# Relation products of a dense adjacency build, shared between POOL and ACT

## The diff under test

The relation product of a group covered five windows in two halves, ten pieces of 125 columns, on POOL. Now POOL makes the pieces of windows 2 to 4 (750 elements a partition in place of 1250), and ACT the four pieces of windows 0 and 1, each as a copy with a scale for each partition. ACT does those of group n+1 between its PSUM copies of group n, after windows 0 and 1. TensorE and DVE wait for a new semaphore, `scaled`, beside `shared`. POOL writes two edge records in every group, not one or two in turn: 250 in the build instead of 188.

```diff
-    GROUPS, SLOTS, BANKS = NT // WN, 3, 5
+    GROUPS, SLOTS, BANKS, MINE = NT // WN, 3, 5, 2
 ...
 # vector, ahead of making `same`
                             v.wait_ge(shared, c * GROUPS + (g - 1))
+                            v.wait_ge(scaled, c * GROUPS + (g - 1))
 ...
 # gpsimd
-                    shape = [P, 2, WN, CELLS]
+                    shape = [P, 2, WN - MINE, CELLS]
 ...
-                    pool.tensor_tensor(cell[n % SLOTS][:, :, :, 1, :], same[:, n % 2, :, :, :],
-                                       weight[:, c % 2, :, g * WN:(g + 1) * WN].unsqueeze(3).to_broadcast(shape),
+                    pool.tensor_tensor(cell[n % SLOTS][:, :, MINE:, 1, :], same[:, n % 2, :, MINE:, :],
+                                       weight[:, c % 2, :, g * WN + MINE:(g + 1) * WN].unsqueeze(3).to_broadcast(shape),
                                        ALU.mult).then_inc(shared, 1)
-                    core.put_edges(pool, 2 - n % 2)
+                    core.put_edges(pool, 2)
 ...
 # tensor
                         if w == 0:
+                            pe.wait_ge(scaled, c * GROUPS + (g + 1))
                             pe.wait_ge(shared, c * GROUPS + (g + 1))
 ...
 # scalar
+                def weigh(s, n, g, w):
+                    for half in range(2):
+                        mul = act.activation(cell[n % SLOTS][:, half, w, 1, :], same[:, n % 2, half, w, :], ACT.Copy,
+                                             scale=weight[:, s, half, g * WN + w:g * WN + w + 1])
+                    if w == MINE - 1:
+                        mul.then_inc(scaled, 1)
 ...
+                            act.wait_ge(summed, c * NT + i + 1)
+                            act.copy(full[:, s, 0, :]...)
+                            act.copy(full[:, s, 1, ...]...).then_inc(moved, 1)
+                            if w < MINE and not last:
+                                if w == 0:
+                                    act.wait_ge(same_set, c * GROUPS + (g + 2))
+                                weigh(s if g + 1 < GROUPS else 1 - s, m * GROUPS + g + 1, (g + 1) % GROUPS, w)
```

More of the change, by code:

```diff
@@ L1832, in dense_build @@
         own = st.bank("own")[:, 0:2 * 3 * 2 * NT].rearrange("p (s f h w) -> p s f h w", s=2, f=3, h=2)
-        own_set, shared, same_set, ready, summed, moved = (
-            st.sem(n) for n in ("own_set", "shared", "same_set", "ready", "summed", "moved"))
+        own_set, shared, scaled, same_set, ready, summed, moved = (
+            st.sem(n) for n in ("own_set", "shared", "scaled", "same_set", "ready", "summed", "moved"))
         stored = [st.sem(f"stored{i}") for i in range(2)]
@@ L1906, in _ @@
             def _(act):
-                def body(c, s, m, q):
[L1908 to L1915, removed]
+                def weigh(s, n, g, w):
[4 more added lines that the diff above has]
+                        mul.then_inc(scaled, 1)
+                def body(c, s, m, q):
+                    for g in range(GROUPS):
+                        last = isinstance(c, int) and c == NT - 1 and g == GROUPS - 1
+                        for w in range(WN):
+                            i = g * WN + w
+                            if i == 0 and (not isinstance(c, int) or c >= 2):
+                                act.wait_ge(stored[s], (q * 3 + m // 2) * 32)
+                            act.wait_ge(summed, c * NT + i + 1)
+                            act.copy(full[:, s, 0, :].rearrange("p (l d) -> p l d", d=ET)[:, :, i * WN:(i + 1) * WN],
+                                     made[w][:, 0:CELLS].rearrange("p (d l) -> p l d", d=WN))
+                            act.copy(full[:, s, 1, i * CELLS:(i + 1) * CELLS], made[w][:, CELLS:2 * CELLS]
+                                     ).then_inc(moved, 1)
+                            if w < MINE and not last:
+                                if w == 0:
+                                    act.wait_ge(same_set, c * GROUPS + (g + 2))
+                                weigh(s if g + 1 < GROUPS else 1 - s, m * GROUPS + g + 1, (g + 1) % GROUPS, w)
+                act.wait_ge(same_set, 1)
+                for w in range(MINE):
+                    weigh(0, 0, 0, w)
                 chunks(act, body)
```

## The computation

```python
# relation attention: a softmax over the edges of a node
e = el[src] + er[dst] + rel_w[etype]
a = exp(e - e_max[dst]) / denom[dst]
out = segment_sum(a[:, None] * nfeat[src], dst)
# GCN, two steps
msgs = h[edge_src] * edge_weight[:, None]
agg  = segment_sum(msgs, edge_dst)
```

## Where the time went without the edit

| what | before |
|---|---|
| median time | 5683.84 us |
| profiled execution | 5689.51 us, span 5687.7 us |
| busy, whole span | PE 4306.7, DVE 3070.5, ACT 1797.7, POOL 4052.0 us |
| stretch 700 to 1100 us (inside the build), 400 us | PE 385.33, DVE 386.37, ACT 188.93, POOL 364.82 us busy; clock 1.00; DMA share 0.39 |
| copy into `weight`, L1851, 25 times | 175 ns shortest, 482 median, 1812 longest |
| ACT copy L1912 (with L1914 one of a pair) | 278 ns, 269 ns; 0.16 us from the start of the first to the start of the second |
| GCN stage, 4180 to 4360 us | DMA share 1.01, 384 GB/s; the packets of 117 records take 3.1% of the 16 engines |

### Profiler output for the unedited kernel

The page is one execution under the profiler, slowest core; times in us unless marked ns, Lnnn a source line. Parts: engine busy times, 40 slices in busy tenths (PEclk is TensorE's granted clock), DMA queues, the critical chain, the costliest instruction groups (busy, mean ns, idle before and its releaser), DMA issues. The chain is left out here.

```text
span 5687.7 us, 102374 instructions
## 1 busy us (share of the span) xinstructions
PE 4306.7 (76%) x38854; PEld 2883.3 (51%) x38854; DVE 3070.5 (54%) x6010; ACT 1797.7 (32%) x4764; POOL 4052.0 (71%) x3669
## 2 busy tenths in 40 slices
PE   1940899954888888846777777748867599999997
PEld 1940788842555555532222222236656366666665
DVE  4940899933666666622222222269911277777775
ACT  0000444432444444421111111112200255555553
POOL 0587799967777777757777777638865477777774
PEclk9975899967999999975555555558888599999998
DMA  2201244334555555532222232223377222222222
GB/s 71 34 5 33 100 143 155 138 89 112 136 139 138 138 138 137 137 54 53 53 60 58 53 65 53 51 74 115 104 272 300 47 59 60 69 59 65 64 60 58
DMA packets 339734, 532.45 MB, mean 94 GB/s; under 512 B 208656, under 2 KB 239438, under 8 KB 323096
## 3 DMA queue, kind: packets, MB, share of 16 engines
q1 hardware_dynamic: 209353, 312.02, 17.1%
q0 software_dynamic: 128512, 213.37, 16.5%
q10 hardware_dynamic: 1386, 0.58, 0.0%
HBM read 413.06 MB, written 112.00 MB: 92 GB/s over the span
## 5 line engine op out<-in xcount | busy, mean ns | idle before, releaser
L216 POOL DMA_INDIRECT edge_rows<-edge_rec,slot x825 | 1013.9, 1229 | 359.4 <-issue 302.3
L3363 POOL DMA_INDIRECT slot_far<-far_rows,slot_rec x882 | 851.6, 966 | 326.6 <-issue 268.0
L2661 POOL DMA_INDIRECT one_src_rows<-one_rows,win_src x882 | 859.9, 975 | 275.6 <-issue 268.6
L2361 POOL DMA_INDIRECT head_src_rows<-head_rows,win_src x882 | 839.8, 952 | 272.1 <-issue 256.7
L3547 DVE TENSOR_TENSOR slot_z<-slot_ps_rep,slot_hid 128x384 f32<-128x384 f32 x1176 | 573.2, 549 | 301.3 <-PE slot_ps_rep L3406 301.3
L1900 PE MATMUL dense_ps_made<-dense_cell,dense_row 128*128 128x250 f32 x2500 | 548.5, 378 | 24.5 <-POOL dense_cell L1883 15.2
L2381 PE MATMUL head_ps_m<-ident,head_src_rows 128*128 128x128 f32 x1764 | 356.3, 288 | 227.8 <-DMA head_src_rows<-head_rows,win_src 225.4
L1900 PEld LDWEIGHTS dense_ps_made<-dense_cell,dense_row 128*128 128x128 f32 x2500 | 469.1, 190 | 103.8 <-ACT dense_full L1914 36.0
L2512 DVE TENSOR_TENSOR head_pos<-head_ps_m,head_small 128x384 f32<-128x384 f32 x588 | 300.3, 552 | 362.9 <-ACT head_small L2460 344.0
L3416 PE MATMUL slot_ps_y<-slot_z,w_z 128*64 128x192 f32 x4704 | 448.5, 333 | 0.7 <-ACT slot_i L3486 0.7
L2680 PE MATMUL one_ps_m<-ident,one_src_rows 128*128 128x128 f32 x294 | 139.9, 476 | 363.9 <-DMA one_src_rows<-one_rows,win_src 363.9
(11 more groups left out here) (357 smaller groups left out, 9356.8 us busy)
## 6 DMA issues: line engine op xcount, KB each, us to landing
gcn_share<-dense_ew SPq DMA_DIRECT2D x50, 1562.5 KB, 16.1
dense_ew<-dense_full SPq DMA_DIRECT2D x25, 1562.5 KB, 5.6
dense_rel<-dense_full SPq DMA_DIRECT2D x25, 1562.5 KB, 9.6
soft_share<-dense_rel SPq DMA_DIRECT2D x25, 1562.5 KB, 7.0
head_rel_b<-win_rel SPq DMA_DIRECT2D x98, 288.0 KB
one_rel_b<-win_rel SPq DMA_DIRECT2D x98, 288.0 KB, 3.5
head_src_rows<-head_rows,win_src POOLq DMA_INDIRECT x882
one_src_rows<-one_rows,win_src POOLq DMA_INDIRECT x882
```

Source lines behind the costliest of these rows:

```text
L216: pool.indirect_dma_start(self.edge_rows, bass.IndirectOffsetOnAxis(ap=self.slot[:, t:t + 1], axis=0), self.edge_rec[:, t, :], None, bound ...
L2361: pool.indirect_dma_start(src_rows[:, s, t, :], None, rows, bass.IndirectOffsetOnAxis(ap=core.win_src[:, w, t:t + 1], axis=0)).then_inc(ro ...
L2661: pool.indirect_dma_start(src_rows[:, s, t, :], None, core.one_rows[t % GROUPS % 2], bass.IndirectOffsetOnAxis(ap=core.win_src[:, w, t:t + ...
L3363: pool.indirect_dma_start(far[:, s, t, :], None, core.far_rows, bass.IndirectOffsetOnAxis(ap=rec[:, w % RECS, t, 0:1], axis=0)).then_inc(r ...
```

## On the chip

Run time stayed within half a per cent, down by 0.37%.

The changed kernel takes 5661.77 us (median of 6 runs, 5659.2 to 5665.06) against 5682.98 us before (6 runs, 5679.61 to 5686.3). The ratio is 0.9963, 95% interval 0.995 to 0.9976, so 21.2 us less. The profiled execution of the kernel after has a span of 5662.5 us, that of the kernel before 5687.7 us, 25.2 us more. So the traces differ by 4 us more than the medians, and figures of stages are those of one trace each.

A forecast was written before the change was run, and what follows sets the result against it. VectorE and POOL were taken to bound the dense build about equally, DMA the GCN stage. Gains of 8 + 5.6 + 1.6 = 15 us, less about 1 us for new waits, gave 5670 us, range 5658 to 5681.

The forecast's parts named there:

- VectorE and POOL are level in the build, TensorE has slack: Dense build: POOL needs 4.5 us a group, VectorE starts a comparison every 4.36 us plus small copies, TensorE needs 4.2 us.
- at the bare VectorE rate nothing would be won: Dense build: POOL falls to 4.35 us a group, just below VectorE, whose unchanged operations alone would give no gain.
- The weight copy of VectorE is held up while a POOL product runs; the shorter product gives back half of 13 us: Dense build: copy averages 693 ns against 175 at its shortest; product 0.6 as long returns 7 us, plus 1 at stage end.
- Ten records in the tanh stage, 5.6 us on the path: Tanh stage: the last record ends at 4426.2, ScalarE at 4420.6; without these records 5.6 us is saved.
- Thirty-five records in the GCN stage are worth 1.6 us: GCN stage, bound by DMA: record packets take 3.1% of 180 us for 117, so 35 fewer save 1.6 us.
- Seventeen records in the last table stage are worth nothing: Last table stage: its stores end it, so taking away seventeen records saves nothing.
- About 1 us for the new waits: Whole kernel: the waits added by the change cost about 1 us, taken off the summed gain.
- The way to the other side, scaled copies that come late on ScalarE: Dense build: TensorE starts each group 0.3 us late, 37 us in all, giving 5706 us; slower had chance 0.07.

## Review

### Why the prediction was right, and where its terms were off

Forecast were 5670 us and a range of 5658 to 5681, faster by over 0.2% as the likeliest. Measured were 5661.77 us, 0.37% faster. The direction and the range held; the gain was 21.2 us where about 14 were forecast. The main cause is that POOL set the pace of the dense build: it needed 4.54 us a group, VectorE 4.43. Four tenths of the relation product left POOL for ScalarE, which shortened the build by 10.5 us, and the time won on POOL took up 62 edge records. Without them the GCN stage, bound by DMA, was 7.1 us shorter (5.6 of it the records', most of the rest a higher clock at its end) and the tanh stage, which had waited for POOL's records, 6.0 us. These are figures of one trace before and one after, which differ by 25.2 us. With the product shared and the records where they had been, the kernel was 8.8 us faster than the one before run beside it (5683.65 against 5692.41 us, interval of the ratio 0.9975 to 0.9994), and its build 12.5 us shorter; stages that the change does not touch differ by up to 3.8 us from trace to trace.

- *VectorE and POOL are level in the build, TensorE has slack; at the bare VectorE rate nothing would be won.* Nearly right, but the small difference that this passes over is what was won. POOL's products followed each other every 4.54 us before, and 0.11 us a group over VectorE's 4.43 makes 13 us in 125 groups. With the product left whole and one record a group POOL waited 89.3 us for VectorE and the build took 568.9 in place of 582.3 us, the floor that VectorE sets.
- *The weight copy of VectorE is held up while a POOL product runs; the shorter product gives back half of 13 us.* The hold-up is real: a copy that takes 0.175 us took up to 1.81 us and ended 0.06 us after the product. As a cost of its own it was read wrongly, and this is the step of the mechanism that failed. It was how a POOL that lagged held VectorE back: with the copy made as a sum with a zero in PSUM, which took 196 ns every time, and POOL's work unchanged, the build became only 3.3 us shorter and the kernel was the same (5690.21 against 5692.41 us, interval of the ratio 0.9985 to 1.0004), because POOL's products still followed each other every 4.51 us and VectorE waited for POOL at its comparison instead. The copy's excess went from 0.52 to 0.08 us a chunk because POOL caught up, not because its product was shorter: with the product at its whole length and one record a group the copy took 178 ns. The term was 8 us with the end of the stage, and measured 10.5. That it came this near, and not at nothing, is in part luck: the excess happened to add up to about what POOL lagged, and the half of it was taken for another reason.
- *Ten records in the tanh stage, 5.6 us on the path.* The path is right, and the stage became 6.0 us shorter, but that is a balance of two. Before, the next stage started 8.2 us after ScalarE was done, at about 1.2 us behind the landing of the last record and not behind its end on POOL; after, it started 1.2 us behind ScalarE: 7.0 us less. Against that ScalarE was done 1.1 us later in the stage, whose first matmuls had the lower clock after the change (0.51 against 0.97).
- *Thirty-five records in the GCN stage are worth 1.6 us, by the packet time of their queue.* This is the term that was mis-sized most: the stage became 7.1 us shorter, and 5.6 us of that are its loads'. The packets of the records take 3.1% of the DMA engines, but while they flow the engines move 383 GB/s, and 424 GB/s when they do not, at a DMA share of 1.01 in both. With no record at all the stage took 193.9 us in place of 213.7. Its loads alone took 211.1 us beside 130 records, 205.5 beside 95 and 190.2 beside none, which is 0.16 us a record in every step, 3 times its packet time (3.1% of 180 us over 117 records, 0.048 us). Most of the remaining 1.5 us is the clock: the last 153 matmuls of the stage, behind its loads, took 12.03 us at a granted clock of 1.00 in the changed kernel and 13.7 us at 0.90 with 130 records and with none. One trace shows the higher clock there, so this part is not to be counted on.
- *Seventeen records in the last table stage are worth nothing.* Nearly right: its matmuls lasted 40.6 us in both kernels, but from its first matmul to the first into `slot_ps_y` in the pair pass it was 102.9 us before and 101.5 after, so up to 1.4 us may be theirs; no run tried it alone.
- *About 1 us for the new waits.* Not seen. VectorE did not wait for the scaled copies. TensorE waited 7.2 us in all for ScalarE to empty its banks, but VectorE, which set the pace, did not wait for TensorE.
- *The way to the other side, scaled copies that come late on ScalarE.* It did not happen, though they took 409 ns each, not 0.28 us: the price had been taken from a PSUM copy. ScalarE was busy 277 of 400 us in the build after the change, against 189 before. The page "ScalarE: Activation LUTs" of the Trainium skill, in "What ACT_TABLE_LOAD costs", gives an ACTIVATE with one operand that holds a value for each partition about 280 ns and 0.833 ns an element, by which an estimate for 125 elements is 384 ns. The trace agrees at its shortest, 382 ns; its median is 412.

### What to carry to other kernels

When two engines look equally full, find out which one paces: take some work off one of them alone and see whether the other starts to wait. A stretched instruction may be only the place where a lagging neighbour holds an engine back, so that removing the stretch returns little. Small scattered writes that fill idle POOL time are not free in a stage bound by DMA; put them where the DMA engines have room (share 0.43 in the build after the change, where 62 more of them cost 2.0 us: 571.8 against 569.8 us), and never let them be the last work of a short stage.

### What the runs showed of the hardware

- A DVE copy from SBUF to SBUF (128x50, f32) took 0.175 us free and 1.80 us when it started 0.55 us into a POOL product that reads SBUF. A copy of 150 columns into PSUM took 0.31 us inside products and outside them. A sum with one input in PSUM took 0.19 to 0.20 us all 25 times, but only three of these lay wholly inside a product.
- While indirect writes of 125 rows of 40 bytes went out every 1.52 us, the large loads of the same core ran at 383 GB/s, without them at 424, though the writes carried 0.72 of 69 MB and took 3.1% of the DMA engines' time by their packets. Why they cost more than their packets was not tried. The page "HBM Reference" of the Trainium skill, in "Specifications (TRN2)", has a core that streams alone at about 425 GB/s. The stretches without records agree, with 422 to 424.
- A scaled copy on ScalarE with a scale for each partition took 409 ns for 125 elements, a plain copy of as many from PSUM 278 ns.
